# A two-layer attention block: x queued first, Wqkv in two parts, work moved between VectorE and GpSimd, and the gated update made in another order

## The chip, the cores and the metric

The kernel runs on the 8 cores of one Trainium2 chip. Each core has two of the sixteen batches and all weights; nothing is exchanged between cores. The metric is the device time of one launch in microseconds, that of the slowest core; lower is better.

## The reference, cut to what matters

Layer one is a transformer block on x [512, 256] per batch (16 heads of 16 columns, causal self-attention, cross-attention to 64 context rows, a feed-forward of 1024). Layer two routes the 64 context rows to the 512 states by a softmax and updates each state by gates.

```python
x = x + self_attn(layer_norm(x, g1, b1), Wqkv, Wproj_sa)      # causal
x = x + cross_attn(layer_norm(x, g2, b2), ctx, Wq_ca, Wkv_ca, Wproj_ca)
x = x + gelu(layer_norm(x, g3, b3) @ Wff1 + bff1) @ Wff2 + bff2
tok = ctx @ W_proj + b_proj
routed = softmax(x @ tok.T / 16) @ tok
ps, inp = ln(x), ln(routed)                                    # with gains
u = sigmoid([ps, inp] @ W_u + b_u);  r = sigmoid([ps, inp] @ W_r + b_r)
cand = tanh([r * ps, inp] @ W_n + b_n)
return ln((1 - u) * x + u * cand)
```

## The kernel before

Everything of a core's two batches stays in SBUF. The order of the work on each engine is written out by hand in `SCHEDULE`: one string for each of SyncE ("sync", which issues all DMAs), GpSimd, ScalarE, VectorE and TensorE, whose words are batch, step and index (`0max.3` is unit 3 of the step `max` of batch one, batches being numbered 0 and 1). `run` walks an engine's string and calls the step's function; the engine does its steps in that order and waits inside them on semaphores. PSUM is three rings of tiles (`bank`, `acc`, `wide`); the order of TensorE's string also hands out the tiles, and a matmul into a tile waits for the last reader of its predecessor (`free`).

The start of a batch: `load_x` brings four tiles of 128 rows (L443), VectorE takes their mean and variance (`ln1_stat`, L956 to L968), GpSimd the power -1/2 (L627), VectorE normalises (`ln1_norm`, L983), TensorE turns the tiles (`ln1T`, L1236), ScalarE multiplies by the gain and adds the bias on the way out of PSUM, one instruction for each of the two halves of columns (L691, into `hT_a`). Ahead of the first turn TensorE multiplies the unit matrix 26 times (`WARM`, L384). `load_first` brings the column vectors and Wqkv in one transfer each (L446, L447); GpSimd copies the q and k columns of Wqkv into another order (`pair`, L612).

Projections `q.f` and `k.f` (L1248, f = 0 and 1 being halves of the heads) leave PSUM in two parts: a rounded high part by ScalarE (L732, L739) and the low part, the difference, by VectorE (`low`, L1009). SyncE stacks two copies of one and one of the other into `q_st` and `k_st` by DMAs (L489), so that one matmul of rounded numbers gives the scores almost exactly. `v.i` projects values (L1271).

The scores are made twice. First `max` (22 units of scores for each batch, L1324 with a mask by L1331) only finds each row's maximum: VectorE reduces batch one's units from the two `wide` tiles (L1050), batch two's from `bank` tiles (L1045). The maxima are turned and stacked (`negm`). Then `st` makes the scores the other way up (L1382, 16 tiles, in `wide` as well), ScalarE takes exp (L820), GpSimd zeroes what the mask hides (`hide`, L646), and `pv` weighs the values (L1395). The exponentials of batch one write where the raw feed-forward weights lay; so they wait for `prepare`, the split of Wff1 and Wff2 into high parts (ScalarE, L709) and low parts (GpSimd, L656). Batch one's `st` and `pv` run beside batch two's `max`.

The last step for each batch: gates r and u, the candidate `n.t` per tile of 128 rows (matmuls L1563 to L1614, tanh L901), then VectorE in `update`: candidate minus state (L1164), times (1 + tanh of the u gate) (L1168), half of that plus state (L1171); then a last layer norm (`fin_stat`, `fin_rstd`, `finish` L994 and L999) and the store.

```python
for _ in range(WARM.get((b, *use), 0)):                                   # L383, in free()
    pe.matmul(spare, ident[:, :], ident[:, :], start=True, stop=True)
elif st == 0:                                                             # exps, in ScalarE
    act.wait_ge(ff_lo, 2)
```

## Time and profile before

| | us |
|---|---|
| three runs: lowest, median, highest | 300.14, 300.85, 301.56 |
| the profiled execution | 301.0 |
| its span on the slowest core (core 1) | 299.0 |
| spans of the eight cores | 294.6 to 299.0 |
| busy in the span: TensorE, VectorE, ScalarE, GpSimd | 261.0, 201.3, 143.2, 91.5 |

The span runs from the first to the last instruction of a core, as the profiler saw it; the time of the execution is longer by what lies around it, 2.0 us here. All times inside the text are us from the start of core 1's span. A busy share is a mean over stages, and matmuls are pipelined, so that a busy TensorE is not yet one at its peak.

### The profile page before, as it was taken

To read this page: it belongs to the slowest core of one execution; us is meant where nothing else is said; L and a number is where in the kernel's file an instruction comes from. 1 tells how busy PE (TensorE), PEld (TensorE's weight loads), DVE (VectorE), ACT (ScalarE), POOL (GpSimd) and SP (SyncE) were. 2 spreads that over 40 slices of the span, in tenths; PEclk is the share of its full clock that TensorE was granted. 3 is DMA by queue.
4 is the path that set the end of the run, shared out by engine and by line. 5 is a ranking of instruction groups with operands and counts; after the bars stand their busy time and mean duration, and the time that the engine had idled before them with its cause. 6 is when DMAs were issued, how large, how long until landed. Compare 5 with 4: busy or idle time off the path is not lost.

```text
span 299.0 us, 4772 instructions; the slowest of 8 cores (294.6 to 299.0 us)
## 1 busy us (share of the span) xinstructions
PE 261.0 (87%) x1764; PEld 178.2 (60%) x1764; DVE 201.3 (67%) x433; ACT 143.2 (48%) x222; POOL 91.5 (31%) x145
## 2 busy tenths in 40 slices
PE   1999998688798988988998679999999998999960
PEld 1956544335344743433554455579889976898960
DVE  4655989845757689254587943687544457599885
ACT  1045633546545267766242059940677056564320
POOL 7284693806233042635010171002310031102011
PEclk9999999758979999997999959999999999999995
DMA  5975981830100000010000000000006060000111
GB/s 163 282 264 187 323 331 38 253 144 1 72 0 2 4 0 2 7 71 0 2 0 0 0 2 1 0 0 3 0 0 213 0 213 0 2 1 0 37 35 70
DMA packets 8789, 20.36 MB, mean 68 GB/s; under 512 B 1088, under 2 KB 3392, under 8 KB 8384
## 3 DMA queue, kind: packets, MB, share of 16 engines
q1 hardware_dynamic: 8768, 20.08, 19.9%
q8 instruction: 14, 0.23, 0.3%
q14 instruction: 7, 0.06, 0.1%
HBM read 11.03 MB, written 2.62 MB: 46 GB/s over the span
## 4 chain that ended last, share of the span: by engine, by line
PE 48%; DVE 10%; ACT 4%; issue 2%; DVEq 1%; POOL 1%; ACTq 0%; POOLq 0%
PE bank L1453 5%; PE bank L1439 4%; PE bank L1236 3%; PE wide L1409 3%; PE bank L1475 3%; ACT gates L820 3%; PE bank L1479 3%; PE bank L1464 2%; PE bank L1476 2%; PE acc L1395 2%; PE bank L1426 2%; PE wide L1566 1%; PE wide L1570 1%; PE wide L1563 1%; PE bank L1260 1%
## 5 line engine op out<-in xcount | busy, mean ns | idle before, releaser
L627 POOL TENSOR_TENSOR rstd<-ve,neg_half 128x2 f32<-128x2 f32 (+1 forms) x22 | 17.5, 797 | 132.6 <-DVE ve L968 130.9
L820 ACT ACTIVATE gates<-wide 128x1024 f32<-128x1024 f32 (+2 forms) x48 | 40.3, 884 | 31.0 <-PE wide L1382 18.1
L646 POOL TENSOR_SCALAR_AFFINE_SELECT gates<-gates 128x512 f32<-128x512 f32 x32 | 20.4, 640 | 52.7 <-ACT gates L820 52.5
L1045 DVE TENSOR_REDUCE negm<-bank 128x1 f32<-128x384 f32 (+3 forms) x44 | 26.1, 636 | 13.8 <-PE bank L1331 13.7
L1382 PE MATMUL wide<-q_st,k_st_r 64*128 64x512 f32 (+3 forms) x128 | 22.6, 411 | 7.0 <-ACT gates L820 4.5
L1395 PE MATMUL acc<-gates,v_sa 128*32 128x512 f32 (+3 forms) x256 | 25.9, 493 | 1.8 <-POOL gates L646 1.5
L1050 DVE TENSOR_REDUCE negm<-wide 128x2 f32<-128x768 f32 (+3 forms) x22 | 23.8, 1120 | 2.3 <-PE wide L1331 2.2
L1382 PEld LDWEIGHTS wide<-q_st,k_st_r 64*128 64x128 f32 x128 | 11.8, 211 | 20.0 <-ACT gates L820 11.8
L637 POOL TENSOR_TENSOR xs<-xs,bias_rows 128x256 f32<-128x256 f32 x24 | 18.0, 781 | 3.8 <-DVE xh L983 2.0
L1475 PE MATMUL bank<-wff_hi,q_st 128*128 128x256 f32 x64 | 18.2, 285 | 0.0
L1479 PE MATMUL bank<-wff_hi,k_st_r 128*128 128x256 f32 x64 | 17.8, 279 | 0.0
L1476 PE MATMUL bank<-wff_lo,q_st 128*128 128x256 f32 x64 | 17.8, 279 | 0.0
L1201 DVE TENSOR_TENSOR k_st_r<-hT_a,q_st 128x512 fp32r<-128x512 f32 x16 | 12.0, 760 | 5.9 <-ACT q_st L843 5.9
L1248 PE MATMUL bank<-hT_a,gates 128*128 128x512 f32 x32 | 15.2, 608 | 0.1
L956 DVE BATCH_NORM_STATS2 stats<-xs 128x6 f32<-128x256 f32 x32 | 12.3, 416 | 4.0 <-DMA xs<-in_x 3.9
L1324 PE MATMUL wide<-k_st_r,q_st 64*128 64x128 f32 (+3 forms) x64 | 12.1, 408 | 3.3 <-DVE negm L1050 2.6
L841 ACT ACTIVATE hT_a<-bank,columns 128x512 f32<-128x512 f32 x16 | 11.1, 692 | 6.4 <-PE bank L1464 4.6
L1453 PE MATMUL bank<-gates_r,wff_hi 128*128 128x512 f32 x32 | 13.1, 411 | 0.0
L1097 DVE STREAM_TRANSPOSE xh<-acc 128x512 f32<-128x512 f32 x8 | 5.7, 713 | 11.0 <-PE acc L1395 11.0
L1324 PE MATMUL bank<-k_st_r,q_st 64*128 64x128 f32 (+3 forms) x64 | 11.2, 399 | 1.8 <-DVE negm L1045 1.7
L1058 DVE TENSOR_REDUCE negm<-bank 128x8 f32<-128x512 f32 x16 | 10.3, 683 | 3.7 <-PE bank L1348 3.7
L1453 PE MATMUL bank<-gates_r,wff_lo 128*128 128x512 f32 x32 | 12.6, 394 | 0.0
(212 smaller groups left out, 646.4 us busy)
## 6 DMA issues: line engine op xcount, KB each, us to landing
k_st_r<-gates_r SPq DMA_DIRECT2D x12, 256.0 KB, 3.7
q_st<-d_w SPq DMA_DIRECT2D x6, 512.0 KB, 4.7
gates<-in_w_ff SPq DMA_DIRECT2D x2, 1024.0 KB, 11.6
q_st<-xh_r SPq DMA_DIRECT2D x8, 256.0 KB, 5.0
wgates<-in_w_gates SPq DMA_DIRECT2D x1, 1536.0 KB, 10.9
d_w<-gates_r SPq DMA_DIRECT2D x3, 512.0 KB, 2.6
xs<-in_x SPq DMA_DIRECT2D x8, 128.0 KB, 3.3
q_st<-gates_r SPq DMA_DIRECT2D x4, 256.0 KB, 4.7
```

Source lines behind the costliest of these rows:

```text
L637: last = pool.tensor_tensor(tile[b][:, t, :], tile[b][:, t, :], row, ALU.add)
L646: pool.affine_select(out=block, in_=block, compare_op=ALU.is_ge, fill=0.0, base=0, pattern=[[0, HG], [1, P]], channel_multiplier=-1).then_ ...
L820: act.activation(heads.rearrange("p (r i) t -> p r i t", i=2), ps[:, :, 0:len(pairs) * w].rearrange("p i (r t) -> p r i t", t=w), ACT.Exp, ...
L1045: dve.tensor_reduce(negm[b][:, qb, e, m:m + per], ps[:, 0:per * w].rearrange("p (h w) -> p h w", w=w), AX.X, ALU.max, negate=True).then_in ...
L1050: dve.tensor_reduce(negm[b][:, qb, :, m:m + per], ps[:, :, 0:per * w].rearrange("p e (h w) -> p e h w", w=w), AX.X, ALU.max, negate=True). ...
L1324: pe.matmul(ps[e][:, at * w:at * w + w], q_st[b][rows, m, qb * P:qb * P + P], k_st[b][rows, m, 0:w], start=(at == 0), stop=False)
L1382: last = pe.matmul(ps[:, i, at * w:at * w + w], k_st[b][64 * i:64 * i + 64, m, kb * P:kb * P + P], q_st[b][64 * i:64 * i + 64, m, kb * P:T ...
L1395: last = pe.matmul(ps[j * QW:j * QW + QW, kb * P:T], v_sa[:, kb, (HG * g + j) * (DH + 1):(HG * g + j) * (DH + 1) + QW], probs[:, st % 2, j ...
L1453: pe.matmul(tiles[f][:, :], w[:, kt, f * P:f * P + P], h3_hi[b][:, kt, :], start=(kt == 0 and w is wff1_hi), stop=False)
L1475: pe.matmul(ps[:, 0:D], gT_hi[b][:, f, tokens], wff2_hi[:, f, :], start=(f == 0), stop=False)
L1476: pe.matmul(ps[:, 0:D], gT_hi[b][:, f, tokens], wff2_lo[:, f, :], start=False, stop=False)
L1479: last = pe.matmul(ps[:, 0:D], gT_lo[b][:, f, tokens], wff2_hi[:, f, :], start=False, stop=(f == NFF - 1))
```

## The change

SyncE queues batch one's x first, then the column vectors and Wqkv in two transfers (q and k columns, then v columns, with a semaphore `v_in` of its own), then batch two's x, the context and its weights. The rows of biases, batch two's context, the late weights and the gate weights come at other places of the queue. A pair of x tiles has its own semaphore. The first turned tile of batch one leaves PSUM half by ScalarE, half by VectorE (`first_turned`; the semaphore `h1` becomes one for each half). GpSimd copies k's columns ahead of q's. Batch two's low parts of q and k go to GpSimd, which makes them from SBUF: ScalarE writes a second, unrounded copy into the space of `wff2_lo`, and `prepare.1` waits until it has been read. The update becomes (1 + t) * cand - (t - 1) * x, twice the new state, with 4 * EPS in the last norm; the part with x (`keep`) is a step of its own. The function `free` multiplies a shorter unit matrix ahead of a `max` unit, but `WARM` has no such entry. The five strings of the order are new; of those the diff shows the first words.

```diff
-        "0load_ctxw 0load_ctx 0load_x 1load_x 0load_first 0load_ff 1load_ctx 0q.0 0k.0 0load_gates 0load_rows "
-        "0k.1 0q.1 1k.0 1k.1 0negm.0 0load_late 1q.0 1q.1 0negm.1 0split_gates.0 0split_gates.1 1negm.0 1negm.1 "
...
+        "0load_x 0load_first 1load_x 0load_ctx 0load_ctxw 0load_ff 0q.0 0k.0 0q.1 0k.1 0load_rows 1load_ctx 1k.0 "
+        "1q.0 1q.1 0load_late 0negm.0 0load_gates 1k.1 0negm.1 0split_gates.0 1negm.0 0split_gates.1 1negm.1 "
         "0split_gates.2 0gates_lows 1gates_lows 0store 1store 0split_gates.3 "
...
-        "0ln1_stat.0 0ln1_stat.1 0ln1_norm.0 1ln1_stat.0 0ln1_norm.1 1blank.0 1blank.1 0q.0 0q.1 0k.0 "
...
+        "0ln1_stat.0 0ln1_norm.0 0ln1_stat.1 0ln1_norm.1 1ln1_stat.0 0ln1T 1ln1_stat.1 1blank.0 1blank.1 "
...
-        "0ctxT 0ln1T 0tokT 0q.0 0q.1 0k.0 0v2 0v.0 0k.1 0v.1 0max.0 0max.1 0k2 0max.2 0max.3 1ln1T 0max.4 0max.5 "
...
+        "0ln1T 0v.0 0ctxT 0q.0 0k.0 1ln1T 0v.1 0q.1 0k.1 0max.0 0max.1 1k.0 0k2 0max.2 0max.3 1q.0 0max.4 0max.5 "
...
-        wff2_lo = sb("wff2_lo", [P, NFF, D], f32r)
+        wff2_plain, wff2_lo = sb_twice("wff2_lo", [P, NFF, D])
...
+        plain = {name: wff2_plain[:, 4 * k:4 * k + 4, :].rearrange("p (f n) d -> p f (n d)", f=NF)
+                 for k, name in enumerate(("q", "k"))}
...
-            "ln1T": [(("ln1T", f), ("h1", f + 1)) for f in range(NF)],
+            "ln1T": [(("ln1T", f), (f"h1_{f}", 1)) for f in range(NF)],
...
+            for name in ("q", "k"):
+                BANK_OF[B - 1, name, i] = [((name, i), (f"{name}_plain_done", i + 1))]
...
-                    sp.dma_start(xs[b][:, t, :], x_v[b][:, t, :]).then_inc(S[f"x_in_b{b}"], 16)
+                    sp.dma_start(xs[b][:, t, :], x_v[b][:, t, :]).then_inc(S[f"x_in{t // 2}_b{b}"], 16)
...
-                sp.dma_start(wqkv_flat, w_qkv).then_inc(qkv_in, 16)
+                w_v = w_qkv.rearrange("p (k n) -> p k n", k=NF)
+                sp.dma_start(wqkv[:, :, 0:2 * D], w_v[:, :, 0:2 * D]).then_inc(qkv_in, 16)
+                sp.dma_start(wqkv[:, :, 2 * D:3 * D], w_v[:, :, 2 * D:3 * D]).then_inc(v_in, 16)
...
-                        sp.wait_ge(S[f"{name}_{('hi', 'lo')[p]}_done"], n(f"{name}_{('hi', 'lo')[p]}_done", b, f + 1))
+                        if b and p:
+                            sp.wait_ge(S[f"{name}_lo_pooled"], f + 1)
+                        else:
...
-                for w in range(2):
+                for w in (1, 0):
...
+            def low(use, hi, lo):
+
+                def step(b, f):
+                    pool.wait_ge(S[f"{use}_hi_done"], n(f"{use}_hi_done", b, f + 1))
+                    pool.wait_ge(S[f"{use}_plain_done"], f + 1)
+                    pool.wait_ge(S[f"{use}_stacked{f}_b{b - 1}"], 16 * 3)
+                    pool.tensor_tensor(lo[:, f, :], plain[use][:, f, :], hi[:, f, :].bitcast(f32), ALU.subtract)\
+                        .then_inc(S[f"{use}_lo_pooled"], 1)
+                return step
+
...
+                if w:
+                    for name in ("q", "k"):
+                        pool.wait_ge(S[f"{name}_lo_pooled"], NF)
...
+            def first_turned(b, _):
+
+                for f in range(NF if b else 1):
+                    ps = full(act, b, ("ln1T", f))
+                    act.activation(hT_a[b][:, f, :], ps[:, :], ACT.Identity, scale=col("g1", f), bias=col("b1", f))\
+                       .then_inc(S[f"h1_{f}"], 1)
...
+                if b:
+                    act.activation(plain["q"][:, f, :], ps[:, :], ACT.Copy).then_inc(S["q_plain_done"], 1)
...
+                if b:
+                    act.activation(plain["k"][:, f, :], ps[:, :], ACT.Copy).then_inc(S["k_plain_done"], 1)
...
-                            dve.wait_ge(S[f"x_in_b{b}"], count)
+                            dve.wait_ge(S[f"x_in{t // 2}_b{b}"], count)
...
-                    dve.tensor_scalar(ve[:, blocks], mv[:, blocks, 1], EPS, None, ALU.add).then_inc(S[f"{ln}_var"], 1)
+                    dve.tensor_scalar(ve[:, blocks], mv[:, blocks, 1], 4 * EPS if ln == "fin" else EPS, None, ALU.add).then_inc(S[f"{ln}_var"], 1)
...
-                    if b:
-                        dve.wait_ge(S[f"{use}_stacked{f}_b{b - 1}"], 16 * 3)
...
+            def keep(b, i):
+
+                dve.wait_ge(S["tu_done"], n("tu_done", b, i + 1))
+                dve.wait_ge(S["xT_done"], n("xT_done", b, NF))
+                for t in (2 * i, 2 * i + 1):
+                    dve.scalar_tensor_tensor(out=xs[b][:, t, :], in0=t_u[b][:, t, :], scalar=1.0, in1=xs[b][:, t, :],
+                                             op0=ALU.subtract, op1=ALU.mult).then_inc(S["kept"], 1)
+
             def update(b, t):
 
                 dve.wait_ge(S["cand_done"], n("cand_done", b, t + 1))
-                dve.tensor_tensor(cand[b][:, t, :], cand[b][:, t, :], xs[b][:, t, :], ALU.subtract)\
-                   .then_inc(S["diff_done"], 1)
-                dve.wait_ge(S["diff_done"], n("diff_done", b, t + 1))
                 dve.wait_ge(S["tu_done"], n("tu_done", b, t // 2 + 1))
-                dve.scalar_tensor_tensor(out=t_u[b][:, t, :], in0=t_u[b][:, t, :], scalar=1.0, in1=cand[b][:, t, :],
+                dve.scalar_tensor_tensor(out=cand[b][:, t, :], in0=t_u[b][:, t, :], scalar=1.0, in1=cand[b][:, t, :],
                                          op0=ALU.add, op1=ALU.mult).then_inc(S["step_done"], 1)
                 dve.wait_ge(S["step_done"], n("step_done", b, t + 1))
-                dve.scalar_tensor_tensor(out=cand[b][:, t, :], in0=t_u[b][:, t, :], scalar=0.5, in1=xs[b][:, t, :],
-                                         op0=ALU.mult, op1=ALU.add).then_inc(S["new_done"], 1)
+                dve.wait_ge(S["kept"], n("kept", b, t + 1))
+                dve.tensor_tensor(cand[b][:, t, :], cand[b][:, t, :], xs[b][:, t, :], ALU.subtract)\
+                   .then_inc(S["new_done"], 1)
 
...
+            def first_turned(b, _):
+
+                for f in range(1, NF):
+                    ps = full(dve, b, ("ln1T", f))
+                    dve.wait_ge(first_in, N_FIRST)
+                    dve.tensor_scalar(hT_a[b][:, f, :], ps[:, :], col("g1", f), col("b1", f), ALU.mult, ALU.add)\
+                       .then_inc(S[f"h1_{f}"], 1)
...
-                    pe.wait_ge(paired, 2 * NF * f + NF * w + NF)
+                    pe.wait_ge(paired, 2 * NF * f + NF * (1 - w) + NF)
...
-                pe.wait_ge(qkv_in, 16)
-                pe.wait_ge(S["h1"], n("h1", b, NF))
+                pe.wait_ge(v_in, 16)
+                for kt in range(NF):
+                    pe.wait_ge(S[f"h1_{kt}"], n(f"h1_{kt}", b, 1))
```

The three places of the order on which the prediction rests follow. First TensorE at the start: L384 (now L390) multiplies the unit matrix, L1236 (L1284) turns normalised x, L1281 (L1330) turns the context, L1248 (L1296) projects q and k, L1271 (L1320) projects v, L1291 and L1302 make features of the context, L1324 (L1373) is the first score unit. Before:

```order
L1281 MATMUL acc<-ident,ctx_sb 128x128
L1281 MATMUL acc<-ident,ctx_sb 64x128
L384 MATMUL bank<-ident 128x128 x26
L1236 MATMUL bank<-ident,xh 128x128 x8
L1291 MATMUL bank<-ctxT,wctx 128x64 x4
L1248 MATMUL bank<-hT_a,gates 128x512 x6
L1302 MATMUL bank<-wctx,ctxT 128x256 x2
L1271 MATMUL bank<-wqkv,hT_a 128x256 x4
L1248 MATMUL bank<-hT_a,gates 128x512 x2
L1271 MATMUL bank<-wqkv,hT_a 128x256 x4
L1324 MATMUL wide<-k_st_r,q_st 128x128 x8
```

And of the change:

```order
L390 MATMUL bank<-ident 128x128 x26
L1284 MATMUL bank<-ident,xh 128x128 x8
L1320 MATMUL bank<-wqkv,hT_a 128x256 x4
L1330 MATMUL acc<-ident,ctx_sb 128x128
L1330 MATMUL acc<-ident,ctx_sb 64x128
L1296 MATMUL bank<-hT_a,gates 128x512 x4
L1284 MATMUL bank<-ident,xh 128x128 x8
L1320 MATMUL bank<-wqkv,hT_a 128x256 x4
L1296 MATMUL bank<-hT_a,gates 128x512 x4
L1373 MATMUL wide<-k_st_r,q_st 128x128 x8
```

The context's turn moved from the head to behind the first value projection, batch two's turn moved in among the projections, and the context's features moved out behind the first score units.

Second, VectorE at the start of the changed kernel: statistics (L992 to L1004), normalised tiles (L1019), the half of the turned tile (L1227), the blank of batch two's `k_st` (L969), the low parts (L1043), the first maximum (L1084); the digit behind `xs`, `xh` and `hT_a` is the batch.

```order
L1019 TENSOR_SCALAR xh0<-xs0,mv,rstd 128x256 x2
L992 BN_STATS stats<-xs1 128x6 x2
L999 BN_AGGR mv<-stats 128x2 x2
L1004 TENSOR_SCALAR ve<-mv 128x2
L1227 TENSOR_SCALAR hT_a0<-bank1,columns 128x512
L992 BN_STATS stats<-xs1 128x6 x2
...
L1043 TENSOR_TENSOR gates0_r<-bank1,gates0_r 128x512
L1043 TENSOR_TENSOR gates0_r<-bank0,gates0_r 128x512
L1043 TENSOR_TENSOR gates0_r<-bank2,xh0_r 128x512
L1084 TENSOR_REDUCE negm0<-wide0 128x2x4
```

The half of the turned tile (L1227) stands behind a round of statistics on batch two's x, and the last two low parts of batch one stand ahead of the first maximum.

Third, TensorE where the maxima of batch one end and its exponentials begin (`q_st0` is batch one's, `q_st1` batch two's). Before, the last three maxima stood between the first and the second score tile (L1382):

```order
L1382 MATMUL wide1<-q_st0,k_st0_r 128x512 x2
L1382 MATMUL wide0<-q_st0,k_st0_r 128x512 x2
L1324 MATMUL wide1<-k_st0_r,q_st0 128x512 x2
L1331 MATMUL wide1<-mask_bf,halves_bf 128x128 x2
L1331 MATMUL wide1<-mask_bf,halves_bf 128x64 x2
L1324 MATMUL wide0<-k_st0_r,q_st0 128x512 x2
```

Of the change, with all maxima and batch two's first unit (L1373 on `q_st1`, L1380) ahead:

```order
L1373 MATMUL bank1<-k_st1_r,q_st1 128x128
L1373 MATMUL bank2<-k_st1_r,q_st1 128x128
L1380 MATMUL bank1<-mask_bf,halves_bf 128x512
L1380 MATMUL bank2<-mask_bf,halves_bf 128x512
L1380 MATMUL bank1<-mask_bf,halves_bf 128x4x64
L1380 MATMUL bank2<-mask_bf,halves_bf 128x4x64
L1431 MATMUL wide0<-q_st0,k_st0_r 128x512 x2
L1431 MATMUL wide1<-q_st0,k_st0_r 128x512 x2
L1431 MATMUL wide0<-q_st0,k_st0_r 128x384 x2
L1431 MATMUL wide1<-q_st0,k_st0_r 128x384 x2
```

The first two score tiles now follow each other with no maximum between them.

## Rows read from the trace of the kernel before

**Rows 1.** Span and mean granted clock of two of the eight cores.

```profile
core 0: 294.7 us, clock 0.958
core 1: 299.0 us, clock 0.941
```

**Rows 2.** Windows: length; busy us (instructions) of PE, PEld, DVE, ACT, POOL; PEclk, DMA, GB/s.

```profile
29.00:62.00 33.00, 27.27 (x202) 14.68 (x202) 30.16 (x37) 16.64 (x25) 20.53 (x22) 0.90 0.69 234
...
200.00:289.00 89.00, 87.71 (x622) 79.56 (x620) 60.56 (x159) 42.71 (x80) 12.89 (x17) 1.00 0.12 42
289.00:299.00 10.00, 0.00 (x0) 0.00 (x0) 6.71 (x22) 0.37 (x1) 1.66 (x2) 0.60 0.15 52
```

**Rows 3.** Timeline of the start: start us, us, engine, line, tiles [idle before].

```profile
1.28 0.30 POOL L540 TENSOR_SCALAR_AFFINE_SELECT ident<-ident 128x128 f32<-128x128 f32 x1 [0.24 <-POOL neg_half L538]
...
1.73 3.47 DVE L929 MEMSET k_st_r<- 128x4096 f32 x1 [1.73 <-PEq L1676]
...
6.88 8.04 PE L384 MATMUL bank<-ident 128*128 128x128 f32 x52
...
9.09 0.75 DVE L956 BATCH_NORM_STATS2 stats<-xs 128x6 f32<-128x256 f32 x2 [3.89 <-DMA xs<-in_x]
...
14.76 1.04 PE L1236 MATMUL bank<-ident,xh 128*128 128x128 f32 x8
...
15.72 1.45 ACT L691 ACTIVATE hT_a<-bank,columns 128x512 f32<-128x512 f32 x2 [3.19 <-PE bank L1236]
...
16.98 5.42 PE L1248 MATMUL bank<-hT_a,gates 128*128 128x512 f32 x12
...
23.39 1.99 PE L1271 MATMUL bank<-wqkv,hT_a 128*128 128x256 f32 x8
```

**Rows 4.** DMA issues: tiles, queue, count, KB each, median us to landing.

```profile
xs<-in_x SPq DMA_DIRECT2D x8, 128.0 KB, 3.3
...
wqkv<-in_w_qkv SPq DMA_DIRECT2D x1, 768.0 KB, 7.8
```

**Rows 5.** Groups of VectorE instructions from 29 to 62 us.

```profile
L1050 DVE TENSOR_REDUCE negm<-wide 128x2 f32<-128x768 f32 (+3 forms) x22 | 23.8, 1120 | 2.3 <-PE wide L1331 2.2
...
L1009 DVE TENSOR_TENSOR gates_r<-bank,gates_r 128x512 fp32r<-128x512 f32 x2 | 1.4, 686 | 0.4 <-ACT gates_r L739 0.4
```

**Rows 6.** Groups of matmuls from 29 to 62 us.

```profile
L1248 PE MATMUL bank<-hT_a,gates 128*128 128x512 f32 x16 | 7.9, 617 | 0.1
...
L1291 PE MATMUL bank<-ctxT,wctx 128*128 128x64 f32 (+1 forms) x8 | 1.5, 298 | 0.0
L1302 PE MATMUL bank<-wctx,ctxT 128*128 128x256 f32 (+1 forms) x4 | 1.3, 430 | 0.0
```

**Rows 7.** Timeline where the score stage begins.

```profile
28.93 0.66 PE L1324 MATMUL wide<-k_st_r,q_st 64*128 64x128 f32 x8
...
29.97 1.22 DVE L1050 TENSOR_REDUCE negm<-wide 128x8 f32<-128x1024 f32 x1 [0.22 <-PE wide L1331]
```

**Rows 8.** Timeline: batch one's last maxima, and exponentials of its third score tile.

```profile
59.45 2.36 DVE L1050 TENSOR_REDUCE negm<-wide 128x2 f32<-128x1024 f32 x2 [0.26 <-PE wide L1331]
...
67.57 1.02 ACT L820 ACTIVATE gates<-wide 128x1024 f32<-128x1024 f32 x1 [3.44 <-PE acc L1395]
```

**Rows 9.** Windows, as in rows 2, at stretches of a lower granted clock.

```profile
56.00:62.00 6.00, 4.02 (x24) 2.02 (x24) 4.80 (x6) 4.17 (x7) 3.35 (x6) 0.50 0.87 331
62.00:68.00 6.00, 6.00 (x34) 2.87 (x34) 1.51 (x4) 2.10 (x4) 0.63 (x1) 0.50 0.25 97
...
82.00:86.00 4.00, 3.65 (x24) 1.50 (x24) 1.68 (x4) 1.90 (x3) 1.22 (x2) 0.61 0.00 0
```

**Rows 10.** Timeline of GpSimd: the second half of the split of the feed-forward weights.

```profile
40.60 4.94 POOL L656 TENSOR_TENSOR wff_lo<-gates,wff_hi 128x512 fp32r<-128x512 f32 x4
```

**Rows 11.** Timeline of VectorE behind the last matmul.

```profile
290.31 0.42 DVE L1164 TENSOR_TENSOR gates<-gates,xs 128x256 f32<-128x256 f32 x1
...
295.12 0.87 DVE L999 SCALAR_TENSOR_TENSOR gates<-gates,rstd,bias_rows 128x256 f32<-128x256 f32 x2
```

24 lines of the change are left out of this document (14 added, 10 removed), and 96 rows, old and new, of the table SCHEDULE.

## The prediction

> **What bounds the kernel now.** I read the cores first, then the windows by stage, then the timeline of the stages that the change touches. The cores run the same program in 294.7 to 299.0 us, the longer ones at a lower mean clock [rows 1]; the profiled execution took 301.0 us for the span of 299.0, and the median of the runs shown, 300.85, is 0.15 below it. So sums are made against 301.0 and end 0.15 lower. In the windows the reader is to see three regimes [rows 2]. From 200 to 289 us TensorE is busy 87.71 of 89 us: whatever is gained before arrives at the end unchanged, and nothing is to be had inside. From 289 on only VectorE works (6.71 of 10 us): its chain is the tail. From 29 to 62 us VectorE is the busiest (30.16 of 33), with TensorE close behind (27.27). Ahead of that stands the start: VectorE's first statistics begin at 9.09, after 3.89 us of waiting for x [rows 3], because x is queued behind the context's weights.
>
> **The start.** x is first in the queue now. It was queued as small transfers with 3.3 us to landing [rows 4], so its first half can be there by 5 us; VectorE's own memset of `k_st` ends at 1.73 + 3.47 = 5.20 [rows 3], and that decides: statistics at 5.2 instead of 9.09, a gain of 3.9. From statistics to the turn of x it took 14.76 - 9.09 = 5.67 us before [rows 3]; I take the same, since VectorE now does the two rounds strictly one after the other, which costs what the round of batch two in between cost before. That gives 10.9, and 11.3 for the end of the turn with its last tile. The 26 warming matmuls are no obstacle: the unit matrix is ready at 1.6, they take 8.04 us [rows 3], and end at 9.7 instead of 14.92.
>
> The turned tile took ScalarE 1.45 us for two halves [rows 3]. In parallel it would take 0.73, but VectorE's half stands behind a round of statistics on batch two's x (0.75 us and the aggregates, about 1.2), begun at 10.9: its half runs from 12.1 to 12.8, when ScalarE alone would also have been done. So I cost this edit at nothing. Should x of batch two be late, that wait is the new stall; it is queued behind 1.3 MB, of the same size as what landed by 9 us before, so I leave it at nothing too.
>
> TensorE: its first projection began at 16.98 [rows 3]. Now v.0 stands first: 1.99 us [rows 3] from 12.8 to 14.8. Then it turns the context, which waits for the context's weights, now behind 1.8 MB. Wqkv stood at that place before and landed 7.49 + 7.8 = 15.3 [rows 4]; I take 15.3 with the turn (bounds 14.8 to 16.5). q.0 and k.0 at 5.42 / 3 = 1.8 us each [rows 3] end at 18.9, batch two's turn (1.04) at 19.9, half a microsecond for a tile to come free, v.1 at 22.4, q.1 and k.1 at 26.0. So the first score unit starts at 26.0, not 28.93 [rows 7]. VectorE still has to make k.1's and q.1's low parts (0.69 each [rows 5]) after ScalarE's high part (about 0.6): the first maximum starts at 28.1, not 29.97 [rows 7]. Splitting Wqkv only lets the q and k columns land before the v columns; both are there before 12.8, at no cost. **Gain at this point: 1.9 us** (bounds 0.7 to 2.5).
>
> **The score stage** ended at 59.45 + 2.36 = 61.8 before [rows 8]. VectorE loses four low parts here, 4 x 0.69 = 2.8 us [rows 5], and one normalised batch. TensorE gains the turned tokens and one more pair of context features (1.5 and 1.3 us [rows 6]) and loses a turn (1.04), so 1.7 us net: it had 27.27 [rows 2] and now needs 29. From 26.0 it cannot end before 55.0. Before, the stage took 3 us more than its busiest engine; in the change TensorE is the busiest, and wherever a projection (7.9 / 4 = 2.0 us [rows 6]) stands between two score units VectorE, without its low parts as filler, idles up to 1 us. I take 59: bounds 55 (a gain of 6.8) and 62 (nothing). **Another 1.0 us, 2.9 in all.** The four low parts cost GpSimd a quarter of 4.94, 1.24 us each [rows 10], and ScalarE four more copies of about 0.6. Both lie beside the stage: after the last projection, about 47, ScalarE needs 1.2, GpSimd 1.24 and then the second split 4.94, which the exponentials wait for: 54.4, ahead of the first exponentials at 59. If that cover goes, each microsecond of lateness is one of the kernel.
>
> On SyncE the maxima's stack of batch one now waits behind batch two's q.1, thus behind GpSimd, until about 49, and the gate weights go behind it; what needs either comes after 58.
>
> **Into the exponentials.** Before, three maxima stood between the first score tiles, and the third exponential came at 67.57 [rows 8]. Now all maxima are done at 59, four score tiles follow each other, and the third exponential waits for the first `pv`, about 5 us later: 64. That is 3.6 us earlier; I take 3.5. The rest up to 200 us holds the same work in nearly the same order: nothing, with 1.5 us either way.
>
> **The tail.** Behind the last candidate, tile three needs two instructions instead of three, 0.46 us [rows 11]; the part with the state runs while VectorE waits for candidates, and the statistics of the first two tiles come one tile sooner. 0.6 us. The new waits there (`keep` for the u gate) hold batch two's low input parts back by under 1 us, which TensorE needs 3 us later.
>
> **Sum:** 3.5 + 0.6 = 4.1; 301.0 - 4.1 = 296.9, less 0.15 is 296.75, and I forecast **297.0 us** by rounding toward no change.
>
> **Rivals.** *The low clock goes.* From 56 to 68 us the granted clock is 0.50, its lower level of 1.2 GHz; it fell after a stretch in which TensorE waited for maxima, and from 62 to 68 TensorE is busy every microsecond, so these 6 us hold 3 us of work at 2.4 GHz [rows 9]. TensorE is better filled now up to 57; if the clock stays up, 3 to 5 us more go: 293. Against it: there is still a wait for the first exponentials. The cores without the two shorter dips, such as the one at 82 to 86 [rows 9], are 4.3 us faster [rows 1], so the slowest core turns on this.
>
> *Given back.* TensorE has 1.7 us more work in the score stage, and all the gain at the start comes from waits ahead of it. If the stage again ends near 62, only the tail's 0.6 and a little are left: 300.3.
>
> *Slower: the clock falls at the start.* Before, TensorE was busy without a break from 6.4 us on. Now its warming ends at 9.7, it waits within the turn and then from 11.3 to 12.8, 1.5 us with nothing. If the clock falls there, work at 1.2 GHz takes double: a low stretch of 4 us as at 82 to 86 [rows 9] costs 2 us, one of 13 us as at 56 to 69 costs 6.5. Below 8 us of low clock the change is still a gain; at 13 us it ends at 297 + 6.5 = 303.5. For it: the dip at 82 also followed waits of about a microsecond. Against it: the waits there were several.
>
> *Slower: GpSimd decides.* If its two last low parts and the second split come over 9 us later than I have them, after 63, exponentials wait for them: 302.5. The place is `ff_lo`, and it would need the biases' rows to land 10 us late.
>
> The Trainium skill, GPSIMD Engine Reference, section Engine selection, advises against this move: elementwise work on a tile belongs on VectorE, and GpSimd takes about twice as long for two inputs. The trace agrees on the price, 1.24 against 0.69 us [rows 5, 10]. By that rule alone the change would lose 4 x 0.55 = 2.2 us where I have it gain: 299.2.
>
> *Part of it does nothing.* The half of the turned tile on VectorE is that already, in my sum.
>
> **Chances.** Forecast 0.50, low clock gone 0.20, given back 0.17, clock falls at the start 0.09, GpSimd 0.04. About 0.5% is what a measurement of this kernel tells from no change, 1.5 us. Faster by more: 0.50 + 0.20 = 0.70; within: 0.17; slower: 0.13. The range 292.0 to 301.0 takes in the score stage's bounds (6.8 and nothing), the middle's 1.5 either way and the first two rivals; it leaves out the slower ones and a little below.
>
> **What would show it.** Statistics at 5.2; the turn's end at 11.3; VectorE's half at 12.1; q.0 at 15.3; the first maximum at 28.1; the last at 59; the third exponential at 64; the granted clock 1.00 up to 15 us; TensorE's last matmul 3.5 us earlier. It is wrong if q.0 starts after 17, if the clock is 0.5 before 26, if the exponentials wait for `ff_lo`, or if TensorE's idle time between 64 and 200 us grows by over 3 us.

## The result, and the profile after

Over four runs the changed kernel took 291.47 us (median; 287.50 to 292.63) against 301.05 us (300.14 to 301.56) of the kernel before. The ratio is 0.964, 95% interval 0.954 to 0.974; it leaves out runs of the slower of the two states that these programs show, the profiled one among them (1.8% above the fastest of the four). The kernel is faster, as forecast, by 9.6 us where 3.85 were forecast, and 0.5 us below the range's low end. The profiled execution took 292.63 us, with a span of 290.6 on core 4.

The cores of the changed kernel differ more than those of the kernel before [rows 1]:

```profile
core 2: 283.9 us, clock 0.979
...
core 4: 290.6 us, clock 0.945
```

So two comparisons are made throughout (a core falls when its granted clock goes to the lower level): slowest with slowest (core 1 before, core 4 after), and the cores with the least low clock (core 0 before, core 2 after), called least disturbed below.

**The start** of the changed kernel on core 4, from the timeline (line numbers are the changed kernel's; [rows 3]):

```profile
5.12 0.69 DVE L992 BATCH_NORM_STATS2 stats<-xs 128x6 f32<-128x256 f32 x2
...
10.41 0.85 PE L1284 MATMUL bank<-ident,xh 128*128 128x128 f32 x4 [0.24 <-DVE xh L1019]
...
11.19 0.78 ACT L724 ACTIVATE hT_a<-bank,columns 128x512 f32<-128x512 f32 x1 [5.14 <-PE bank L1284]
11.74 0.75 DVE L992 BATCH_NORM_STATS2 stats<-xs 128x6 f32<-128x256 f32 x2 [0.97 <-DMA xs<-in_x]
...
12.93 0.81 DVE L1227 TENSOR_SCALAR hT_a<-bank,columns 128x512 f32<-128x512 f32 x1
...
13.89 3.75 PE L1320 MATMUL bank<-wqkv,hT_a 128*128 128x256 f32 x8 [2.63 <-DVE hT_a L1227]
...
17.86 2.31 PE L1296 MATMUL bank<-hT_a,gates 128*128 128x512 f32 x3
```

The statistics begin at 5.12 and the turn ends at 11.26, as forecast. Then batch two's x is 0.97 us late, VectorE's half of the turned tile waits behind its statistics to 12.93, and TensorE has nothing to do for 2.63 us. v.0 then takes 3.75 us instead of 1.99: the granted clock has fallen to its lower level, as the windows of core 4 show [rows 2, 9]:

```profile
10.00:15.00 5.00, 2.13 (x9) 1.37 (x8) 3.73 (x13) 0.78 (x1) 3.42 (x9) 0.78 1.04 264
15.00:20.00 5.00, 5.00 (x12) 3.05 (x11) 4.00 (x4) 0.00 (x0) 4.56 (x10) 0.54 0.91 329
56.00:62.00 6.00, 4.50 (x32) 2.51 (x32) 5.26 (x11) 2.06 (x4) 2.40 (x3) 0.59 0.87 260
62.00:68.00 6.00, 6.00 (x42) 3.09 (x46) 1.42 (x3) 2.54 (x5) 3.92 (x6) 0.55 0.37 140
200.00:281.00 81.00, 81.00 (x582) 74.24 (x581) 55.11 (x147) 41.80 (x77) 12.21 (x16) 1.00 0.13 46
```

Seven of eight cores fall between 12 and 20 us; before, none did. The last row is new too: from 200 us on TensorE has no wait at all, where it had 1.3 us of them [rows 2]. On core 2 the clock stays up, and there it is the context's weights that hold q.0 back, to 16.49:

```profile
16.22 0.44 PE L1330 MATMUL acc<-ident,ctx_sb 128*128 128x128 f32 x2 [0.64 <-DMA wctx<-in_w_ctx]
...
16.49 3.60 PE L1296 MATMUL bank<-hT_a,gates 128*128 128x512 f32 x8
```

**Into the exponentials**, timeline of core 2 [rows 8, 10]. All maxima of batch one come first now, then the score tiles:

```profile
50.97 4.97 POOL L681 TENSOR_TENSOR wff_lo_r<-gates,wff_hi 128x512 fp32r<-128x512 f32 x4 [2.31 <-ACT wff_hi L741]
52.12 4.62 DVE L1084 TENSOR_REDUCE negm<-wide 128x2 f32<-128x1024 f32 x4 [0.52 <-PE wide L1380]
...
54.53 0.50 PE L1373 MATMUL wide<-k_st_r,q_st 64*128 64x512 f32 x2 [0.53 <-DVE negm L1084]
...
56.28 2.09 ACT L856 ACTIVATE gates<-wide 128x1024 f32<-128x1024 f32 x2 [4.92 <-PE wide L1431]
...
61.36 1.02 ACT L856 ACTIVATE gates<-wide 128x1024 f32<-128x1024 f32 x1 [1.29 <-PE wide L1431]
```

The last maximum ends at 56.74 (61.8 on core 1 before), the third tile's exponentials come at 61.36 (forecast 64). GpSimd's second split ends at 55.94 (forecast 54.4), only 0.34 us ahead of the first exponential: it does not decide, but by little.

**The tail**, VectorE of core 4 [rows 11]: two instructions for each of the last tiles instead of three.

```profile
281.54 0.42 DVE L1207 SCALAR_TENSOR_TENSOR gates<-gates 128x256 f32<-128x256 f32 x1
281.99 0.42 DVE L1211 TENSOR_TENSOR gates<-gates,xs 128x256 f32<-128x256 f32 x1
...
286.69 0.87 DVE L1035 SCALAR_TENSOR_TENSOR gates<-gates,rstd,bias_rows 128x256 f32<-128x256 f32 x2
```

**Where the time went.** The table cuts the span at marks: starts of the first q projection, the first score unit, batch one's last maximum, the third tile's exponential, the 25th and 33rd of the 48 exponentials, the last `pv` product, the first product of the feed-forward's high parts and the last row of them; then TensorE's end and the span's end. Each entry is the difference of two starts in the timeline.

| stretch, us | slowest: before | after | | least disturbed: before | after | |
|---|---|---|---|---|---|---|
| start to q.0 | 16.98 | 17.86 | +0.88 | 16.54 | 16.49 | -0.05 |
| to first score | 11.95 | 11.44 | -0.51 | 11.78 | 10.38 | -1.40 |
| to last maximum | 31.67 | 28.66 | -3.01 | 31.08 | 28.65 | -2.43 |
| to third tile's exponential | 6.97 | 9.08 | +2.11 | 6.58 | 5.84 | -0.74 |
| to 25th exponential | 38.40 | 36.14 | -2.26 | 36.55 | 35.47 | -1.08 |
| to 33rd | 10.70 | 9.47 | -1.23 | 10.70 | 9.48 | -1.22 |
| to last pv | 25.74 | 24.58 | -1.16 | 24.26 | 24.58 | +0.32 |
| to feed-forward of batch one | 37.32 | 36.82 | -0.50 | 37.82 | 36.42 | -1.40 |
| to its end for batch two | 45.98 | 46.03 | +0.05 | 46.00 | 46.03 | +0.03 |
| to TensorE's end | 63.24 | 61.42 | -1.82 | 63.33 | 61.47 | -1.86 |
| to the span's end | 10.02 | 9.09 | -0.93 | 10.05 | 9.10 | -0.95 |
| sum | 298.97 | 290.59 | -8.38 | 294.69 | 283.91 | -10.78 |

On the slowest core 0.53 us came ahead of the third tile's exponential and 7.85 behind it. The forecast had it the other way round: 3.5 ahead, 0.6 behind. Up to TensorE's end the granted clock averages 0.95 on both slowest cores, which is 27.3 us at the lower level before and 27.2 after, and 0.97 and 0.99 on the least disturbed ones, 17.0 and 6.8 us. So the gain of the slowest core is not less low clock in sum; of the 10.78 us of the least disturbed, about 5 at most can be (an estimate: 10.2 us fewer at half the clock).

### The profile page after: what moved, and what is told of

It reads as the page before. It is cut to its first block, busy times and chain, and to the rows that moved or that the text cites. A ratio compares the mean times of both kernels' runs of the same rounds, so it can differ in the third digit from the quotient of the medians.

```text
span 290.6 us, 4795 instructions; the slowest of 8 cores (283.9 to 290.6 us)
## 1 busy us (share of the span) xinstructions
PE 260.3 (90%) x1764; PEld 177.9 (61%) x1764; DVE 197.0 (68%) x430; ACT 146.8 (51%) x227; POOL 99.0 (34%) x149
## 4 chain that ended last, share of the span: by engine, by line
PE 51%; DVE 8%; ACT 3%; issue 1%; DVEq 1%; POOL 1%; ACTq 0%
PE bank L1502 5%; PE bank L1488 4%; PE bank L1284 3%; PE bank L1525 3%; PE bank L1524 3%; PE bank L1528 3%; PE bank L1513 3%; PE bank L1308 3%; PE wide L1458 2%; PE acc L1444 2%; ACT gates L856 2%; PE bank L1475 2%; PE wide L1431 2%; PE wide L1615 1%; PE wide L1619 1%
## 5 line engine op out<-in xcount | busy, mean ns | idle before, releaser
L856 ACT ACTIVATE gates<-wide 128x1024 f32<-128x1024 f32 (+2 forms) x48 | 39.7, 885 | 26.7 <-PE wide L1431 17.4
L1084 DVE TENSOR_REDUCE negm<-wide 128x2 f32<-128x768 f32 (+3 forms) x22 | 23.6, 1120 | 3.7 <-PE wide L1380 3.7
L1431 PE MATMUL wide<-q_st,k_st_r 64*128 64x512 f32 (+3 forms) x128 | 20.7, 393 | 5.2 <-ACT gates L856 5.1
L1431 PEld LDWEIGHTS wide<-q_st,k_st_r 64*128 64x128 f32 x128 | 11.0, 201 | 17.2 <-ACT gates L856 15.1
L1525 PE MATMUL bank<-wff_lo_r,q_st 128*128 128x256 f32 x64 | 17.9, 280 | 0.0
L1296 PE MATMUL bank<-hT_a,gates 128*128 128x512 f32 x32 | 16.0, 634 | 0.0
L1092 DVE TENSOR_REDUCE negm<-bank 128x8 f32<-128x512 f32 x16 | 10.2, 681 | 7.8 <-PE bank L1397 7.8
L1373 PE MATMUL wide<-k_st_r,q_st 64*128 64x128 f32 (+3 forms) x64 | 12.0, 391 | 3.1 <-DVE negm L1084 2.7
L1019 DVE TENSOR_SCALAR xh<-xs,mv,rstd 128x256 f32<-128x256 f32 x32 | 12.4, 436 | 3.3 <-POOL rstd L639 3.3
L1249 DVE TENSOR_TENSOR k_st_r<-hT_a,q_st 128x512 fp32r<-128x512 f32 x16 | 11.4, 726 | 4.8 <-ACT q_st L879 4.8
L992 DVE BATCH_NORM_STATS2 stats<-xs 128x6 f32<-128x256 f32 x32 | 12.3, 415 | 1.2 <-DMA xs<-in_x 1.0
L1320 PE MATMUL bank<-wqkv,hT_a 128*128 128x256 f32 x32 | 9.7, 457 | 3.5 <-DVE hT_a L1227 2.6
```

Of the source, the lines that this page charges most:

```text
L856: act.activation(heads.rearrange("p (r i) t -> p r i t", i=2), ps[:, :, 0:len(pairs) * w].rearrange("p i (r t) -> p r i t", t=w), ACT.Exp, ...
L1084: dve.tensor_reduce(negm[b][:, qb, :, m:m + per], ps[:, :, 0:per * w].rearrange("p e (h w) -> p e h w", w=w), AX.X, ALU.max, negate=True). ...
L1431: last = pe.matmul(ps[:, i, at * w:at * w + w], k_st[b][64 * i:64 * i + 64, m, kb * P:kb * P + P], q_st[b][64 * i:64 * i + 64, m, kb * P:T ...
L1525: pe.matmul(ps[:, 0:D], gT_hi[b][:, f, tokens], wff2_lo[:, f, :], start=False, stop=False)
```

## The experiments

The theory: what the forecast set at nothing, the order of the work behind the first exponentials, is worth 4 to 5 us, the shorter update about 1; ahead of it the gain rests on low parts, maxima and loads moved together, and on the clock that stays up if TensorE waits less. Rivals are in each expectation. Cores fall to the low clock differently from execution to execution, so the experiments are read by stretches and by the least disturbed core. A ratio to the kernel before stands where it was had.

**The changed kernel again, twice.**

> The changed kernel once more, as the kernel against which the others of this call stand on the same chip. Theory: its stretches between marks (first projection to first score, first score to last maximum, and so on to TensorE's end) are fixed by the order to 0.1 us wherever the clock is up, and only the stretches of low clock differ from core to core; so the least disturbed core takes 283.5 to 284.5 us again, from the first score to the last maximum 28.65, from the last matmul to the end 9.1, and the slowest core shows 25 us or more of low clock ahead of TensorE's end. Rival: the stretches differ by over 0.3 us between cores at the same clock; then a comparison of stretches between kernels says little.

> The changed kernel a third time, beside the last two on the same chip. Theory: the least disturbed core takes 283 to 284.3 us again, and at most three of eight cores run at a granted clock of 0.50 from 55 to 60 us on. Rival: most cores do, in which case the count in the first two profiles was luck and not the order's.

Least disturbed cores 283.0 and 283.5 us; ratio of the first repetition 0.970 (0.955 to 0.985). First score to last maximum was 28.67 and 28.66 us on cores without low clock in it, the tail 9.08 to 9.24 on all. The stretches are the order's; the theory holds, though 283.0 lies 0.5 below the range given. The slowest core of the first repetition (core 6, 291.6) again had a low clock at the start (0.60 from 12 to 20 us) and at the switch from the maxima to the exponentials (0.75 from 50 to 66). The count for the switch stands in the table further down.

**The order behind 95 us, and its last part.**

> The changed kernel, but from the second half of batch one's exponentials' end on (TensorE from proj of batch one, VectorE behind batch two's first split of maxima, ScalarE from batch two's second score tile, GpSimd behind its first masked tile) in the order of the kernel before, with the part with the state ahead of the first and third candidate. Theory: the order of the work behind 97 us is worth what the stretches between marks shrank in the least disturbed cores: 1.2 us from the 25th to the 33rd exponential, 1.1 to 1.4 from the last pv to the first feed-forward matmul, 1.8 from the last product of the feed-forward's first layer to TensorE's end; so these stretches have their old lengths of 10.7, 37.3 to 37.8 and 63.2 us again, and TensorE's end is 3.5 to 4.5 us later in the least disturbed core, at 277.5 to 278.5. Rival: VectorE was late there in the kernel before because it brought a delay along from the score stage, and with the changed score stage ahead of it the old order costs under 1.5 us beyond the 1.8 already found for the last stretch.

> The changed kernel, but from the turn of batch two's third layer norm on (TensorE, VectorE, ScalarE) and from psn's power on (GpSimd) in the order of the kernel before, with the part with the state ahead of the first and the third candidate. Theory: the stretch from 213 us to TensorE's end lost 1.9 us because the new order keeps TensorE fed (1.26 us of waits went, at the turn of the state, ahead of the routed sums and ahead of the low input parts); so TensorE's end comes 1.3 to 1.9 us later than in the changed kernel in its least disturbed core (274.8), at 276.1 to 276.7, and the tail of 9.1 stays. Rival, the one of the prediction: nothing is to be had in that stretch; the end stays within 0.3 of 274.8, and the 1.9 us came from elsewhere (the shorter update).

```diff
 TensorE, mid_old, from proj of batch one on (changed kernel -, order before +)
-0proj.0 1max.16 1st.0 0proj.1 1st.1 1max.17 1pv.0 1st.2 1max.18 1st.3 1pv.1
+0proj.0 0proj.1 1st.0 1max.15 1max.16 1st.1 1max.17 1pv.0 1st.2 1max.18 1pv.1
...
-1max2.0 1max2.1 0proj2.1 1max2.2 1v2 1max2.3 1negm2
+1max2.0 1max2.1 0proj2.1 1max2.2 1max2.3 1v2 1negm2
...
 VectorE, both: ahead of the candidates
+0keep.0 0n.0 1psn_low 0n.1 0keep.1 0n.2 0n.3
```

Core 1 of mid_old reaches the third tile's exponential at 61.36, as core 2 of the changed kernel does, and then loses: TensorE ends at 279.28 instead of 274.81, 4.47 us later. The stretches have their old lengths (10.70, 37.82 and 63.25 us). The groups of TensorE's matmuls from 97 us on in mid_old (last columns: idle time before them, and what ended it):

```profile
L1488 PE MATMUL bank<-wproj,k_st 128*128 128x256 f32 x32 | 7.7, 384 | 0.3 <-DVE k_st L1142 0.3
L1397 PE MATMUL bank<-q_st,k_st_r 64*128 64x256 f32 x32 | 3.9, 319 | 3.6 <-DVE negm L1092 2.9 <-ACT k_st L805 0.7
L1373 PE MATMUL bank<-k_st_r,q_st 64*128 64x512 f32 (+1 forms) x14 | 3.2, 446 | 1.4 <-DVE negm L1079 1.3
...
L1560 PE MATMUL bank<-tok,gates 64*128 64x256 f32 x16 | 2.3, 402 | 0.5 <-ACT gates L905 0.5
```

and the same in the changed kernel, core 2:

```profile
L1397 PE MATMUL bank<-q_st,k_st_r 64*128 64x256 f32 x32 | 4.0, 324 | 2.1 <-DVE negm L1092 2.0
...
L1373 PE MATMUL bank<-k_st_r,q_st 64*128 64x512 f32 (+1 forms) x10 | 2.1, 418 | 0.2 <-DVE negm L1079 0.2
```

Matmuls of the cross-attention's maxima wait 2.1 instead of 3.6 us, batch two's last maxima 0.2 instead of 1.4, the routed sums no longer 0.5. These are waits of a few tenths each, in a stage where TensorE is busy nine tenths of the time. From the third tile's exponential to its end TensorE waits 13.4 us instead of 16.3, 2.9 of the 4.47; its busy time there is lower by the other 1.6 us, and why was not shown. end_old has its last stretch at 63.24 us in core 7 (61.47 in the changed kernel): 1.77 us, as expected. Ratios to the kernel before: 0.981 (0.974 to 0.988) and 0.981 (0.962 to 0.999).

**The update.**

> The changed kernel with the update of the kernel before: candidate minus state, times (1 + t), half of that plus state, and nothing in the step of the part with the state. Theory: the shorter update is worth the 0.95 us that the time from TensorE's last matmul to the span's end shrank (10.05 to 9.1); here it is 9.9 to 10.1 again, and TensorE's end stays at 274.8 in the least disturbed core. Rival: the 0.6 of the prediction, so the tail is 9.7. Second rival: with the part with the state gone from VectorE ahead of the candidates (8 instructions of 0.42), TensorE's end comes up to 1 us earlier, and the whole stays the same.

```diff
 def keep(b, i):
-    dve.scalar_tensor_tensor(out=xs[b][:, t, :], in0=t_u[b][:, t, :], scalar=1.0, in1=xs[b][:, t, :], ...)
+    pass
 def update(b, t):
-    cand = (t_u + 1) * cand;  cand = cand - xs
+    cand = cand - xs;  t_u = (t_u + 1) * cand;  cand = 0.5 * t_u + xs
```

The last tile on VectorE, core 4:

```profile
275.38 0.42 DVE L1202 TENSOR_TENSOR gates<-gates,xs 128x256 f32<-128x256 f32 x1
275.83 0.42 DVE L1206 SCALAR_TENSOR_TENSOR gates<-gates 128x256 f32<-128x256 f32 x1
276.29 0.42 DVE L1209 SCALAR_TENSOR_TENSOR gates<-gates,xs 128x256 f32<-128x256 f32 x1
```

The tail is 10.30 us instead of 9.10 here, 1.2 us for the update where the forecast had 0.6: two tiles, not one, still queue for their update when TensorE ends (the first row's candidate starts 1.6 us behind TensorE's end at 273.79), and both save an instruction, 0.46 us each by the starts of these rows. The remaining 0.3 us is the third tile's start: with the longer updates of the first two tiles ahead of it, it comes 0.33 us behind TensorE's end instead of 0.05. The second rival is not borne out: the last stretch of TensorE is 61.37 us on this core, and on the cores of the changed kernel it is 61.37 to 61.47.

**Low parts on GpSimd, and maxima ahead of the score tiles.**

> The changed kernel with batch two's four low parts back on VectorE, one maximum behind each projection, and without ScalarE's four copies. Theory: VectorE is the engine that the score stage waits for, so 4 x 0.69 = 2.8 us come back there: the last maximum of batch one starts at 57.5 to 58.5 instead of 55.5 in the least disturbed core, and the kernel is 2 to 3 us slower, 293 to 295. Rival one: TensorE is the bound, the low parts fill VectorE's waits, and the last maximum stays within 0.5 of 55.5. Rival two, the rule that a tile's elementwise work belongs on VectorE: with 4 x 0.55 us of GpSimd saved and four copies of 0.6 on ScalarE gone, faster by 1 to 2 us, 289.5 to 290.5.

> The changed kernel with the last three maxima of batch one between its first two score tiles on TensorE, as before. Theory: the exponentials of the first tile then start some 2 us earlier, but those of the second 3 to 4 us behind them, and the fifth exponential, 5.83 us behind the start of the last maximum in the changed kernel, comes 0.5 to 1 us later, as it did before (6.58); all later marks move by that. Rival, from the prediction: putting the maxima ahead gave 0.6 us or more by itself on top of the 2.9 of the score stage. Second rival: no difference, within 0.2.

> The kernel before with one move on TensorE alone: the last three maxima of batch one ahead of its first score tile. Theory: in the kernel before and in max_between all cores ran 10 to 17 us at a granted clock of 0.50 from 53 to 59 us on, in the changed kernel 1 to 3 of 8 did, so it is the waits of TensorE among the first score tiles and the last maxima (3.0 us between 53.6 and 60.7 in the kernel before) that bring this low stretch. With the maxima ahead the waits for the exponentials go, the low stretch is 6.8 us or less in most cores, the exponentials of the third tile come 2.5 to 4.5 us earlier in the least disturbed core (61.5 to 63.5 instead of 65.9), and the span there is 290 to 292 instead of 294.6. Rival: the last maximum ends on VectorE at 60.5 as before, the exponentials of the first two tiles then start later than in the kernel before, the low stretch stays at 10 us in all cores, and the third tile comes within 1 us of 65.9; then the move pays only together with the low parts on GpSimd.

```diff
 low_dve: VectorE, GpSimd
-0max.0 0max.1 0max.2 0max.3 0max.4 0max.5 0k2
+0max.0 0max.1 0max.2 1k.0 0max.3 0max.4 1q.0 0max.5 0k2
-1k.0 1q.0 0bias_a 1k.1 1q.1 0prepare.1
+0bias_a 0prepare.1
 max_between: TensorE
-1ctxT 0max.19 0max.20 0max.21 1max.0 0st.0 0st.1 1max.1
+1ctxT 0st.0 0max.19 0max.20 0max.21 0st.1 1max.0 1max.1
 before_maxahead: TensorE of the kernel before
-0max.18 0st.0 0max.19 0max.20 0max.21 0st.1
+0max.18 0max.19 0max.20 0max.21 0st.0 0st.1
```

With the low parts back on VectorE, first score to last maximum takes 30.44 us on core 4 (clock up in it), not 28.65, and TensorE's score matmuls wait 4.6 us for VectorE's maxima:

```profile
L1364 PE MATMUL wide<-k_st_r,q_st 64*128 64x128 f32 (+3 forms) x64 | 12.0, 387 | 4.6 <-DVE negm L1075 4.5
```

In the changed kernel (core 2) the same matmuls wait 3.0 us:

```profile
L1373 PE MATMUL wide<-k_st_r,q_st 64*128 64x128 f32 (+3 forms) x64 | 11.7, 386 | 3.0 <-DVE negm L1084 2.7
```

So the four low parts are worth 1.8 us in that stage. The least disturbed core of low_dve takes 288.2 us, 4 to 5 more than in the changed kernel: 1.9 of it lie in the next stretch, where its clock is at the lower level from 58 us on, the rest at the start, and all its cores fall. Its ratio to the kernel before is 0.988 (0.976 to 0.999). The Trainium skill, GPSIMD Engine Reference, section Engine selection, would have these four on VectorE. Here the measurement goes against that rule: GpSimd's 1.28 us each are beside the path, VectorE's 0.69 on it.

The edit of max_between also moves batch two's first unit behind the score tiles. It costs far more than any theory had: 292.0 us in its least disturbed core, 8 to 9 more than the changed kernel, ratio 0.991 (0.987 to 0.996). Its first exponential waits for the split on GpSimd, and the next maxima wait for the tile which that exponential holds, and the first score tile for the stacked maxima (core 6, ScalarE's timeline, then groups of TensorE's matmuls):

```profile
56.70 1.94 ACT L856 ACTIVATE gates<-wide 128x1024 f32<-128x1024 f32 x2 [4.58 <-POOL wff_lo_r L681]
```

```profile
L1373 PE MATMUL wide<-k_st_r,q_st 64*128 64x128 f32 (+3 forms) x64 | 12.6, 414 | 3.9 <-DVE negm L1084 2.2 <-ACT gates L856 1.4
...
L1431 PE MATMUL wide<-q_st,k_st_r 64*128 64x512 f32 (+1 forms) x6 | 1.9, 695 | 2.1 <-DMA q_st<-hT_a 1.9 <-DVE negm L1084 0.2
```

The low parts on GpSimd make the split end 10 us later than before (at 55.9, [rows 10] ends it at 45.5); the maxima ahead hide just that. And the same move in the kernel before gains nothing: 296.0 us in the least disturbed core (294.7 before), ratio 1.006 (1.002 to 1.010). The rival there was right: the last two low parts still stand among the maxima on VectorE, TensorE waits for it as long as before, and the exponentials begin at 59.46 (core 6) instead of 54.19 (core 0 before):

```profile
L1324 PE MATMUL wide<-k_st_r,q_st 64*128 64x128 f32 (+3 forms) x64 | 11.9, 404 | 4.4 <-DVE negm L1050 4.3
```

The granted clock from 50 to 66 us, one window for each of the eight cores, of these kernels:

```
kernel           core 0    1    2    3    4    5    6    7
before             0.68 0.67 0.68 0.66 0.68 0.60 0.68 0.69
before_maxahead    0.73 0.68 0.77 0.72 0.63 0.68 0.68 0.68
low_dve            0.89 0.57 0.61 0.93 0.79 0.57 0.56 0.82
max_between        0.76 0.68 0.71 0.74 0.73 0.69 0.65 0.78
changed            0.79 1.00 1.00 0.79 0.72 1.00 1.00 1.00
after_again        1.00 1.00 1.00 1.00 1.00 1.00 0.75 1.00
after_third        0.89 1.00 1.00 1.00 0.89 0.82 1.00 1.00
```

Every core falls in this window where one or both of the two moves are missing; with both, 7 of 24 do, and 5 more have a low stretch of 3.4 us elsewhere between 38 and 81 us. TensorE's waits from the first score to the third tile's exponential go the same way: 5.35 us on core 0 before, 5.49 on core 6 of before_maxahead, 5.2 on core 4 of low_dve, 7.3 on core 6 of max_between, 4.2 on core 2 of the changed kernel. That these waits bring the fall is argued from this and not shown: core 4 of the changed kernel fell with 3.9. So the maxima ahead pay only with the low parts on GpSimd, and part of what they pay, on the cores that do not fall, is clock; the low parts on GpSimd were not run by themselves in the kernel before.

**The start.**

> The changed kernel with the context's weights, the context and both batches' x queued in the old order, ahead of the column vectors and Wqkv. Theory: the new start rests on x first: here the statistics begin near 9 again, the warming ends at 9.6 and TensorE waits some 4 us to the turn at 14.3 to 14.8, v.0 starts near 17, q.0 near 19 and the first score at 29.5 to 30, 3 to 4 us behind the changed kernel; what follows is as long as there, so the least disturbed core takes 286.5 to 288, and the clock falls at the start in all cores. Rival: the score stage waits for VectorE anyway and takes the delay up; then the last maximum is less than 1.5 us later than in the changed kernel.

> The kernel before with the first six words of SyncE's order alone changed to those of the change (x, column vectors and Wqkv, batch two's x, context, its weights). Theory: x first is worth nothing without the new order on TensorE: its first step there turns the context, which waits for the context's weights, now at about 15 to 16 us, and the 26 products of 8 us and the turn of x stand behind it; so the statistics start at 5.2, but the turn of x at 23.5 to 24.5 instead of 14.3 to 14.8, and the kernel is 8 to 10 us slower than before in its least disturbed core, 302 to 305 of span instead of 294.6. Rival: VectorE's head start in statistics, blanks and low parts is kept and gives 3 us or more of that back by the last maximum, so under 6 us slower.

> The changed kernel with both halves of the first turned tile made by ScalarE, as before. Theory: VectorE's half is late (12.7 to 13.7 in the changed kernel, behind a round of statistics that waits for batch two's x), ScalarE's second half would end at 12.6; so v.0 starts at 12.7 instead of 12.9 to 13.9, but TensorE then waits for the context's weights to 15.2 to 16.2, and q.0 starts no earlier: the time stays within 0.3 in the least disturbed core, and the wait in front of v.0 gets shorter, so fewer cores fall to 0.50 at 13 us. Rival: the half on VectorE is worth its 0.73 us; then q.0 comes up to 0.7 later here.

> The changed kernel with seven more products of the unit matrix (0.305 us each in its profile, 2.1 in all) between the first turn and v.0, where TensorE waits 2.4 to 2.6 us. Theory: this wait makes the granted clock fall to 0.50 at 13 us, which 7 of 8 cores of the changed kernel show, for 3.4 or 6.8 us, and the cores with the longest stretch come to the score stage 1.1 to 2.2 us late and fall again at 57. Then here no core falls before 50, q.0 starts at 16.5 on all cores instead of 16.5 to 17.9, fewer cores fall at 57, and the slowest core gains 2 to 5 us: 286 to 289.5. Rival: the fall at 13 us has another reason or is made good by the score stage; then cores still fall there, or they do not and the time stays at 290 to 292.

```diff
 loads_old: SyncE of the changed kernel; x_only: SyncE of the kernel before, the other way round
-0load_x 0load_first 1load_x 0load_ctx 0load_ctxw 0load_ff
+0load_ctxw 0load_ctx 0load_x 1load_x 0load_first 0load_ff
 turn_act
-    for f in range(NF if b else 1):
+    for f in range(NF):
-1ln1_stat.0 0ln1T 1ln1_stat.1
+1ln1_stat.0 1ln1_stat.1
 warm_gap
-WARM = {(0, "ln1T", 0): 26}
+WARM = {(0, "ln1T", 0): 26, (0, "v", 0): 7}
```

loads_old: statistics at 7.0 to 8.3 us, first score at 29.0 to 31.2, least disturbed core 286.0, 3.0 us above that of the changed kernel, ratio 0.978 (0.973 to 0.982). All its cores fall at the start. Nothing takes the 3 us up later, as the theory said. x_only shows that the load order alone is harmful: 303.6 us in the least disturbed core, 9 more than before, ratio 1.030 (1.024 to 1.035), because TensorE's first step now waits for the weights that were put last (core 5):

```profile
15.16 0.66 PE L1281 MATMUL acc<-ident,ctx_sb 128*128 128x128 f32 x2 [15.16 <-DMA wctx<-in_w_ctx]
15.62 7.84 PE L384 MATMUL bank<-ident 128*128 128x128 f32 x52
23.30 1.04 PE L1236 MATMUL bank<-ident,xh 128*128 128x128 f32 x8
```

turn_act: v.0 starts at 12.8 to 13.0 us on all cores, q.0 at 15.1 to 16.5 (15.1 to 18.4 in the repetition beside it), least disturbed core 282.6 against 283.0. VectorE's half of the turned tile is worth nothing or costs a few tenths. warm_gap: no core falls between 12 and 20 us, and q.0 starts at 15.0 to 17.5; five of eight cores still fall later, the slowest core takes 289.2, ratio 0.969 (0.957 to 0.981). Filling the wait ahead of v.0 took the fall at the start away, here and in best1 below. The length of that wait alone does not decide, as cores 0 and 2 of warm_gap still waited 2.65 and 2.25 us there and did not fall, while core 1 of the changed kernel fell with 1.69. Taking the fall away did not show in the time.

**Can the start give more?**

> The changed kernel with three edits at the start: both halves of the turned tile on ScalarE, the turn of the context behind k.0 instead of ahead of q.0, and five products of the unit matrix (0.305 us each) ahead of v.0. Theory: v.0 starts at 12.8, q.0 at 14.8 without the wait for the context's weights (15.2 to 17.9 in the changed kernel), the first score at 25.2 to 25.6 on all cores, and no core falls at 13 us; every later mark moves as far, so the least disturbed core takes 282.2 to 283, the slowest 285 to 288. Rival: the projections then wait for the copies of the k and q columns on GpSimd, or the low parts of VectorE come no earlier, and the first maximum starts at 27.9 as in the changed kernel's best cores.

> best1 with VectorE's blank of batch one's k_st (3.47 us) moved from ahead of the first statistics to behind the second pair of normalised tiles, batch two's blanks behind the low part of k.0, and 22 products of the unit matrix instead of 26. Theory: the first tiles of x landed at 2.9 to 4.6 us in all runs, so the statistics start at 3.5 to 4.6 instead of 5.12, v.0 at 11.6 to 12.2 instead of 12.8, q.0 at 13.4 to 14.0, the first score at 24.2 to 25, and the least disturbed core takes 281 to 282. Rival: the second pair of tiles lands at 5.5 to 6.1 and Wqkv's parts at 8 to 11, so the copies of the k columns on GpSimd or the v columns decide; then q.0 stays at 14.4 to 14.6 and nothing is gained.

> best1 with the blank of batch one's k_st in two halves, the first behind batch two's statistics, the second and batch two's blanks behind the low part of k.0, each half awaited by its own stack, and 22 products of the unit matrix. Theory: best2 lost its early start because GpSimd's zeroing, which the copies of v.0 on ScalarE wait for, stood behind statistics of batch two that the blank had made late (TensorE waited 2.96 us ahead of batch two's turn); here these statistics stand ahead of the blank, so v.0 starts at 11.5 to 12.3, q.0 at 13.3 to 14.0, batch two's turn at 17.3 to 18.5, the first score at 24.2 to 25.2, and the least disturbed core takes 281 to 282. Rival: batch two's x lands at 9 to 13 us whatever stands on VectorE, so its turn comes no earlier than in best1 (19.06), and the first score stays at 25.3 to 25.6.

```diff
 best1: turn_act, five products ahead of v.0, and on TensorE
-0ln1T 0v.0 0ctxT 0q.0 0k.0 1ln1T
+0ln1T 0v.0 0q.0 0k.0 0ctxT 1ln1T
 best3: best1, and on VectorE
-1ln1_stat.0 1ln1_stat.1 1blank.0 1blank.1 1ln1_norm.0 0q.0 1ln1_norm.1 0k.0 0k.1
+1ln1_stat.0 1ln1_stat.1 0blank.0 1ln1_norm.0 0q.0 1ln1_norm.1 0k.0 0blank.1 1blank.0 1blank.1 0k.1
```

best1 starts q.0 at 14.6 on seven cores and 14.9 on the last; first score 25.3 to 26.3, least disturbed core 282.6 us, slowest 286.4, ratio 0.962 (0.952 to 0.971). best2 and best3 start q.0 at 13.2 to 14.6, but batch two's turn then waits, in best2 because copies of v.0 on ScalarE wait for GpSimd's zeroing, which stood behind late statistics; first scores at 26.6 to 29.2 and 25.4 to 27.8. Best2's row on core 6:

```profile
20.07 1.09 PE L1285 MATMUL bank<-ident,xh 128*128 128x128 f32 x8 [2.96 <-ACT v_sa L785]
```

best2 has a ratio of 0.963 (0.958 to 0.969). Neither it nor best1 is told apart from the changed kernel (0.964) by its interval; best3 has no ratio, and its least disturbed core takes 282.7 us. best1's least disturbed core is 0.4 us ahead of that of the changed kernel, 0.2 of them in the stretch to the last `pv`, far behind the edit and not traced.

## Why the prediction was wrong

The sign was right and the size was not: 9.6 us where 3.85 were forecast.

- **The step that failed** is "the rest up to 200 us holds the same work in nearly the same order: nothing", with its companion for 200 to 289 us, "nothing is to be had inside". mid_old puts the old order back from about 95 us on and loses 4.47 us of TensorE's time, 1.8 of it behind 212 us (end_old). Busy 87.71 of 89 us left 1.29 us of waits, and they went entirely (the last window above). Ahead of 200 us the waits were there to see in the same view, and I did not count them.
- **The tail** was mis-sized: 0.6 for 1.2 us (upd_old; 0.95 in the whole change). I counted the last tile alone.
- **The start**: statistics, the turn's end and the uselessness of VectorE's half came as forecast. q.0 did not: 16.49 to 17.86 for 15.3, because batch two's x was late by up to 0.97 us, VectorE's half behind it, TensorE waited for the context's weights to 16.22 on core 2, and the clock fell. So the first maximum came at 28.8 to 31.0 for 28.1. On the slowest core both signs that the prediction named came, q.0 after 17 and a clock of 0.5 before 26. Still, x first is worth 3 us in the new order (loads_old).
- **The score stage** took 28.65 us from first score to last maximum, 2.4 less than before on the least disturbed cores, more than the 1.0 allowed; 1.8 are the low parts (low_dve). TensorE is its busiest engine, as forecast (26.05 us from 27 to 56 us on core 2, VectorE 24.85), but with 25.7 us of work between the two marks instead of the 29 that I added up. The 29 rested on a window of 33 us that holds more than this stage: between the same marks TensorE was busy 26.3 us before (core 0), so the 1.7 us of added work did not show. What remains of its waits is for VectorE's maxima.
- **The rivals.** The low clock at 56 us did not go or stay, but went on most cores; the slowest core still has it. Each was given as a case of the whole kernel, and it is one of each core. The clock fell at the start too, on 7 of 8 cores (0.09 in the forecast), for less than the 8 us from which it would have decided. GpSimd's split did not decide, with 0.34 us to spare; in max_between it did.

What was missed behind the first exponentials (5.2 us on the least disturbed cores, 6.9 on the slowest, to TensorE's end) is more than the whole forecast sum of 4.1.

## What to carry to other kernels

A re-planned order is work to be costed: list the waits of the bounding engine in every stage, however short, and ask for each whether the new order fills it; a share of nine tenths busy over 100 us still holds 10 us. Moves that depend on each other (low parts to another engine, maxima ahead of what needs their result; loads first, consumers first) cannot be priced one by one: by itself, in the kernel before, loads first cost 9 us (x_only) and the maxima ahead gained nothing (before_maxahead). Where the clock falls by core, compare stretches on cores whose clock was up, and treat the slowest core as a draw over eight.

## What the runs showed of the hardware

The price of low clock: core 4 of the changed kernel was 6.7 us slower than core 2 with the same program, and most of that lies in the stretches in which its granted clock was lower: to the third tile's exponential it is 5.7 us behind. A fall at the start goes with one at the switch: in the six profiles in which the start and the order up to the exponentials are the changed kernel's (changed, after_again, after_third, upd_old, end_old, mid_old), 7 of the 8 cores with a granted clock of 0.68 or less from 12 to 20 us were below 1.00 again from 50 to 66 us, and 7 of the other 40. In loads_old, 7 of 7 and none of 1. Yet with the fall at the start taken away, 3 of 8 cores fell at the switch in warm_gap and 4 of 8 in best1. What carries from the one to the other was not settled.
